# A transformer block with FP4 feed-forward: every batch in two halves of its queries, quantisation on one engine

**Trace summary.** The page is one execution under the profiler, slowest core; times in us unless marked ns, Lnnn a source line. Parts: engine busy times, 40 slices in busy tenths (PEclk is TensorE's granted clock), DMA queues, the critical chain, the costliest instruction groups (busy, mean ns, idle before and its releaser), DMA issues.

```text
span 314.1 us, 4458 instructions
## 1 busy us (share of the span) xinstructions
PE 235.3 (75%) x1485; PEld 100.6 (32%) x1485; DVE 203.8 (65%) x518; ACT 195.6 (62%) x297; POOL 106.3 (34%) x123
## 2 busy tenths in 40 slices
PE   8795988787388859778895798798959956642823
PEld 6352221121033312223331333254434523522522
DVE  4795146925926993637699956326954797889382
ACT  2338678777256756896884588959867963340510
POOL 2000012352622073213244474031443253465441
PEclk9979599999769998999999699979989989765765
DMA  7700000276400036620000446200000000000000
GB/s 190 190 0 3 0 2 1 83 136 175 81 0 0 2 86 130 145 44 4 0 0 13 132 74 164 56 11 0 10 0 10 3 9 0 8 18 0 19 8 17
DMA packets 18325, 14.34 MB, mean 46 GB/s; under 512 B 2478, under 2 KB 17776, under 8 KB 18288
## 3 DMA queue, kind: packets, MB, share of 16 engines
q1 hardware_dynamic: 16924, 13.82, 18.8%
q10 hardware_dynamic: 1376, 0.20, 0.4%
HBM read 8.25 MB, written 5.77 MB: 45 GB/s over the span
## 4 chain that ended last, share of the span: by engine, by line
PE 33%; DVE 29%; ACT 16%; issue 10%; DMA 4%; SPq 4%; POOL 3%; POOLq 0%; ACTq 0%; DVEq 0%
ACT probs L873 9%; PE ps_o L673 7%; PE scores L517 3%; PE scores L634 3%; DVE n L1194 3%; PE ps_t L693 3%; PE ps_o L683 3%; DVE qn L1117 2%; DVE hid L1232 2%; DVE amax L1111 2%; DVE hid L1231 2%; DVE n L1198 2%; DMA k_stack<-stack_scratch 2%; SPq L464 2%; DMA stack_scratch<-parts 2%
## 5 line engine op out<-in xcount | busy, mean ns | idle before, releaser
L873 ACT ACTIVATE probs<-scores 128x1024 f32<-128x1024 f32 x128 | 126.6, 1023 | 45.5 <-PE scores L634 37.9
L673 PE MATMUL ps_o<-probs,v_sb 128*32 128x512 f32 x384 | 54.9, 645 | 8.4 <-ACT oT L881 7.9
L634 PE MATMUL scores<-q_stack,k_stack 51*128 51x512 bf16 x192 | 35.1, 413 | 18.6 <-ACT probs L873 12.4
L1363 POOL TENSOR_TENSOR qr<-qn,qm 128x352 f32<-128x352 f32 (+3 forms) x23 | 23.3, 1015 | 45.3 <-DVE qm L1121 40.9
L1371 POOL TENSOR_TENSOR x<-ffn_out,x 128x128 f32<-128x128 f32 x16 | 7.8, 486 | 64.4 <-DVE ffn_out L1242 64.4
L634 PEld LDWEIGHTS scores<-q_stack,k_stack 51*128 51x128 bf16 x192 | 7.3, 95 | 52.5 <-ACT probs L873 32.0
L1332 POOL TENSOR_TENSOR rot_sq<-rot 128x512 f32<-128x512 f32 x6 | 6.2, 1040 | 52.6 <-DVE rot L1039 52.6
L1364 POOL TENSOR_TENSOR qr<-qr,qm 128x352 f32<-128x352 f32 (+3 forms) x23 | 23.1, 1005 | 1.8
L906 ACT ACTIVATE sig<-sig 128x352 f32<-128x352 f32 x16 | 7.9, 493 | 20.3 <-DVE sig L1215 20.3
L683 PE MATMUL ps_o<-probs,v_sb 128*32 128x256 f32 x256 | 18.8, 415 | 1.8 <-ACT oT L881 1.8
L747 PE MATMUL ps_f<-wd_T,hqT 128*128 128x128 f32 x90 | 17.6, 346 | 2.4 <-ACT hqT L887 2.1
(11 more groups left out here) (168 smaller groups left out, 459.0 us busy)
## 6 DMA issues: line engine op xcount, KB each, us to landing
stack_scratch<-parts SPq DMA_DIRECT2D x36, 128.0 KB, 2.3
q_stack<-stack_scratch SPq DMA_DIRECT2D x6, 384.0 KB, 5.6
k_stack<-stack_scratch SPq DMA_DIRECT2D x6, 384.0 KB, 5.6
x_sb<-in_L_attn_x SPq DMA_DIRECT2D x4, 256.0 KB, 6.8
out_dram<-x SPq DMA_DIRECT2D x16, 64.0 KB, 1.6
pick<-row_picks SPq DMA_DIRECT2D x1, 384.5 KB, 5.3
cos<-cos_rows SPq DMA_DIRECT2D x1, 256.0 KB, 4.1
sin<-sin_rows SPq DMA_DIRECT2D x1, 256.0 KB, 4.1
```

The source lines that it names most:

```text
L634: ins = pe.matmul(sc[:, j, i, :], head_rows(k_stack, b % 2, h, K_ROWS)[:, kt * P:(kt + 1) * P], head_rows(q_stack, b % 2, h, K_ROWS), star ...
L673: ins = pe.matmul(ps_o[32 * i:32 * i + 32, :], v_sb[:, b % 2, kt * H + 4 * g + i, :], probs[:, (2 * n + i // 2) % 4, i % 2, :], start=(kt ...
L873: act.activation(probs[:, n % 4], sc[:, j], ACT.Exp).then_inc(s_exp, 1)
L1363: link(pool.tensor_tensor(qr[:, 0:n], qn[:, slot, 0:n], qm[:, slot, 0:n], ALU.add))
```

**Starting point.**

| what | value |
|---|---|
| median of 3 runs | 316.55 us |
| the profiled execution: its time, its span | 315.92 us, 314.1 us |
| PE busy | 235.3 us (75%) |
| DVE busy | 203.8 us (65%) |
| ACT busy | 195.6 us (62%) |
| POOL busy | 106.3 us (34%) |
| granted TensorE clock, mean | 0.881 of full speed |

**Task.**

```python
mod = (silu(c) @ w_mod).reshape(4, 6, 1, 128)
sa, ca, ga, sb, cb, gb = (mod[:, i] for i in range(6))
ga, gb = sign(ga) * max(abs(ga), 0.25), sign(gb) * max(abs(gb), 0.25)      # sign(0) = 1
h = layernorm(x) * (1 + ca) + sa
q, k, v = heads(h @ w_qkv.T + b_qkv)
q, k = rms_norm(rope(q)) * q_gamma, rms_norm(rope(k)) * k_gamma
x = x + ga * (softmax(q @ k.T / sqrt(8)) @ v @ w_out.T + b_out)
h = layernorm(x) * (1 + cb) + sb
def fp4(a):          # in blocks of 16 along the last axis
    scale = max(max(abs(block)) / 6, 1e-12)
    return round_to_grid(block / scale) * scale        # 0 .5 1 1.5 2 3 4 6
hidden = silu(fp4(h) @ fp4(w_gate).T) * (fp4(h) @ fp4(w_up).T)
out = x + gb * (fp4(hidden) @ fp4(w_down).T)
```

**Modification.** All four batches become two jobs of 256 queries, so that the steps behind attention of the first half run while the second half is attended to. The feed-forward tiles have new ticks. The second part of each FP4 rounding moves from GpSimd to VectorE; the residual sums too, where they take the place of the multiplication by the gate, which is folded once per batch into w_out and w_down by GpSimd. The modulation rows are computed for four batches at once on 4 partitions and then spread over 128 by four matmuls. The feed-forward weights have a buffer of their own and are loaded at the start, quantised and turned during batch 0 and early batch 1. ScalarE takes the exponential of the gate from PSUM, and VectorE multiplies gate and up from PSUM. ScalarE comes to the copy of the attention output ahead of the exponential of the same tick.

```diff
-PROJECT = (5, 13)
-FIRST_PROJECT = (3, 7)
-TERMS, SQUARE, SUM_SQUARES, RMS, NORMALISE, SPLIT, PARTS = 1, 2, 5, 5, 8, 10, 5
-VALUES, FIRST_VALUES, BOUND, SPREAD = (22, 24), (9, 10), 16, 18
-PICK = 14, 16
-COPY, TURN, DIVIDE, C_TURN, C_COPY, PROJECT_OUT, GATE_A, RESIDUAL = range(8)
-LN2_STATS, LN2_RSTD, LN2_APPLY, XQ_SCALE, XQ_ROUND, XQ_TURN, XQ_COPY, FIRST, PITCH = range(8, 17)
-WHOLE = (0, 1, 1, 2, 2, 4, 5, 5, 8, 8, 9, 10, 13, 15, 16, 18, 8)
-BEFORE_LAST = (0, 1, 2, 2, 2, 4, 5, 7, 7, 7, 9, 13, 13, 15, 15, 18, 4)
-HALF_1 = (0, 1, 2, 4, 5, 6, 7, 7, 8, 8, 9, 12, 12, 14, 14, 18, 4)
-HALF_2 = (0, 1, 2, 3, 3, 6, 5, 7, 9, 10, 11, 12, 14, 14, 14, 14, 5)
-GATE_0, GATE_1, COPY_0, COPY_1, CAP, SIGMOID, HIDDEN, ROUND, H_TURN, H_COPY, DOWN, GATE_B, ADD, STORE = range(14)
-TILE = (1, 2, 1, 3, 4, 4, 6, 9, 12, 13, 14, 15, 16, 33)
-LATE_TILE = (1, 1, 0, 2, 4, 2, 4, 6, 10, 14, 13, 17, 19, 30)
-MOD_ROWS, CLEAR_SECOND, MOD_FINISH, BASE_0 = (1, 3, 5, 8), 9, 9, 21
-W_SCALE, W_ROUND, W_TURN, W_COPY = (21, 28, 29), (23, 25, 31), (8, 10, 11), (7, 10, 12)
+FIRST_PROJECT, FIRST_VALUES = (3, 7), (9, 10)
+PROJECT = (FIRST_PROJECT, (7, 13), (5, 13), (5, 13))
+FIRST_STEPS = (1, 2, 5, 5, 8, 10, 5)
+STEPS = (1, 3, 5, 5, 6, 9, 3)
+TERMS, SQUARE, SUM_SQUARES, RMS, NORMALISE, SPLIT, PARTS = range(7)
+VALUES = (FIRST_VALUES, (20, 31), (25, 25), (18, 19))
+PICK, BOUND = (14, 16), 16
+COPY, TURN, DIVIDE, C_TURN, C_COPY, PROJECT_OUT, RESIDUAL = range(7)
+LN2_STATS, LN2_RSTD, LN2_APPLY, QUANTISE, XQ_TURN, XQ_COPY, FIRST, PITCH = range(7, 15)
+FIRST_A = (0, 1, 2, 4, 5, 7, 8, 9, 9, 11, 12, 15, 17, 20, 8)
+FIRST_B = (0, 1, 2, 4, 4, 8, 7, 7, 8, 10, 10, 14, 17, 18, 8)
+HALF_A = (0, 1, 2, 3, 5, 6, 7, 8, 9, 9, 12, 13, 16, 18, 8)
+HALF_B = (0, 1, 2, 4, 4, 6, 7, 7, 8, 9, 12, 14, 15, 18, 8)
+LAST_A = (0, 2, 3, 3, 3, 6, 8, 8, 9, 9, 9, 14, 16, 18, 7)
+LAST_B = (0, 0, 1, 6, 3, 7, 7, 8, 9, 10, 12, 14, 15, 14, 7)
+UP, GATE, COPY_UP, EXP, CAP, SIGMOID, HIDDEN, H_TURN, H_COPY, DOWN, COPY_OUT, STORE = range(12)
+TILE = (0, 2, 0, 3, 4, 4, 6, 12, 13, 15, 15, 38)
+LATE_TILE = (2, 5, 3, 5, 2, 5, 7, 14, 13, 18, 22, 29)
+MOD_ROWS, MOD_SPREAD, CLEAR_SECOND, GATED_OUT, GATED_DOWN, BASE = 0, (4, 6, 7, 12), 8, 12, (30, 33), 20
+W_SCALE, W_TURN, W_COPY = (11, 15, 23), (15, 23, 31), (22, 28, 34)
...
-        jobs = [(b, 0, T) for b in range(B - 1)] + [(B - 1, 0, T // 2), (B - 1, T // 2, T // 2)]
+        jobs = [(b, t0, T // 2) for b in range(B) for t0 in (0, T // 2)]
         J = len(jobs)
-        stages = [WHOLE] * (B - 2) + [BEFORE_LAST, HALF_1, HALF_2]
+        stages = [FIRST_A, FIRST_B] + [HALF_A, HALF_B] * (B - 2) + [LAST_A, LAST_B]
...
+            sp.wait_ge(s_pads, 3)
+            for i, w in ((0, w_gate), (1, w_up)):
+                for n in range(NI):
+                    rows = min(P, I - n * P)
+                    at = (i * NI + n) * P
+                    sp.dma_start(ffn_rows[0:rows, at:at + C], w[n * P:n * P + rows, :]).then_inc(s_fw, 16)
+            sp.dma_start(ffn_rows[:, 2 * NI * P:2 * NI * P + I], w_down).then_inc(s_fw, 16)
...
+            def modulation_rows():
                 pe.wait_ge(s_wmod, 16)
+                pe.matmul(ps_f[0:B, :], sil[:, :], wmod[:, 2 * C:6 * C], start=True, stop=True).then_inc(s_m_full, 1)
+            def spread_rows(b):
+                pe.wait_ge(s_mod, 1)
+                pe.wait_ge(s_m_free, b + 1)
+                pe.matmul(ps_f[:, :], ident[0:B, b:b + 1].broadcast_to([B, P]), mod_rows[:, :, :].rearrange("b i c -> b (i c)"),
+                          start=True, stop=True).then_inc(s_m_full, 1)
...
+                half, g, kt = 2 * u // U, u * 2 // T % G, 2 * u % T + j
+                for i in range(4):
+                    h, at = 4 * g + i, i // 2 * (L // 2)
+                    ins = pe.matmul(sc[:, j, i % 2, at:at + L // 2],
+                                    head_rows(k_stack, b % 2, h, K_ROWS)[:, kt * P:(kt + 1) * P],
+                                    head_rows(q_stack, b % 2, h, K_ROWS)[:, half * (L // 2):(half + 1) * (L // 2)],
+                                    start=True, stop=True)
                 ins.then_inc(s_sc, 1)
...
+                pe.wait_ge(s_gated, 1)
                 for t in range(t0, t0 + nt):
-                    ins = pe.matmul(ps_t[:, t * P:(t + 1) * P], o_cT[:, t * P:(t + 1) * P], w_T[:, 3, :],
+                    ins = pe.matmul(ps_t[:, t * P:(t + 1) * P], o_cT[:, t * P:(t + 1) * P], w_gated[:, b, :],
...
-                    ins = pe.matmul(out_bank[:, 0:C], hqT[:, n, :], wd_T[:, n, :], start=(n == 0), stop=(n == NI - 1))
+                    ins = pe.matmul(out_bank[:, 0:C], hqT[:, n, :], wd_gated[:, f, n, :], start=(n == 0), stop=(n == NI - 1))
...
+            def copy_up(f, t):
+                act.wait_ge(s_u_full, T * f + t + 1)
+                if T * f + t >= 2:
+                    act.wait_ge(s_g_free, T * f + t - 1)
+                act.activation(up[:, t % 2], ffn_banks[f, "u", t][:, 0:I], ACT.Copy).then_inc(s_u_free, 1)
+            def gate_exp(f, t):
+                act.wait_ge(s_g_full, T * f + t + 1)
+                if T * f + t >= 2:
                     act.wait_ge(s_hid, T * f + t - 1)
+                act.activation(sig[:, t % 2], ffn_banks[f, "g", t][:, 0:I], ACT.Exp, scale=-1.0).then_inc(s_sig_e, 1)
...
             def mod_finish():
+                dve.wait_ge(s_m_full, 1)
+                rows = ps_f[0:B, :].rearrange("b (i c) -> b i c", i=4)
+                gates = rows[:, 0:4:3, :]
+                dve.tensor_scalar(mod_high[:, :, :], gates, 0.25, None, ALU.max)
+                dve.tensor_scalar(mod_rows[:, 2, :], rows[:, 2, :], 1.0, None, ALU.add)
+                dve.tensor_copy(mod_rows[:, 1, :], rows[:, 1, :])
+                link(dve.tensor_scalar(mod_low[:, :, :], gates, -0.25, None, ALU.min))
+                dve.scalar_tensor_tensor(mod_high[:, :, :], gates, 0.0, mod_high[:, :, :], ALU.is_ge, ALU.mult)
+                low = dve.scalar_tensor_tensor(mod_low[:, :, :], gates, 0.0, mod_low[:, :, :], ALU.is_lt, ALU.mult)
+                low.then_inc(s_m_free, 1)
+                dve.wait_ge(s_m_free, 1)
+                dve.tensor_tensor(mod_rows[:, 0:4:3, :], mod_high[:, :, :], mod_low[:, :, :], ALU.add).then_inc(s_mod, 1)
...
+            def quantise(dst, src, blocks):
                 n = blocks * QB
                 s3 = src.rearrange("p (b k) -> p b k", k=QB)
                 wide = lambda a: a.unsqueeze(2).broadcast_to([P, blocks, QB])
                 link(dve.tensor_scalar(bshrunk[:, 0:blocks], amax[:, 0:blocks], TIE_DOWN / 6.0, 1e-12 * TIE_DOWN,
                                        ALU.mult, ALU.max))
                 inverted = dve.reciprocal(brecip[:, 0:blocks], bshrunk[:, 0:blocks])
+                dve.tensor_scalar(bscale[:, 0:blocks], amax[:, 0:blocks], 1.0 / 6.0, 1e-12, ALU.mult, ALU.max)
                 link(inverted)
+                link(dve.tensor_tensor(qn[:, 0:n].rearrange("p (b k) -> p b k", k=QB), s3,
                                        wide(brecip[:, 0:blocks]), ALU.mult))
+                link(dve.tensor_scalar(qm[:, 0:n].bitcast(I32), qn[:, 0:n].bitcast(I32), EXP_MASK, None, ALU.bitwise_and))
+                link(dve.tensor_scalar(qm[:, 0:n], qm[:, 0:n], 1.0, HALF_STEP, ALU.max, ALU.mult))
+                link(dve.tensor_tensor(qr[:, 0:n], qn[:, 0:n], qm[:, 0:n], ALU.add))
+                link(dve.tensor_tensor(qr[:, 0:n], qr[:, 0:n], qm[:, 0:n], ALU.subtract))
+                dve.tensor_tensor(dst.rearrange("p (b k) -> p b k", k=QB), qr[:, 0:n].rearrange("p (b k) -> p b k", k=QB),
+                                  wide(bscale[:, 0:blocks]), ALU.mult).then_inc(s_qb, 1)
...
-            def gate_a(j):
+            def residual(j):
                 b, t0, nt = jobs[j]
+                if b >= X2S:
+                    dve.wait_ge(s_out[b % X2S], 16 * T * (b // X2S))
                 dve.wait_ge(s_t_full, t_use(j, "p") + 1)
                 at = slice(t0, t0 + nt)
-                dve.tensor_tensor(attn_out[:, at, :], ps_t[:, :].rearrange("p (t c) -> p t c", t=T)[:, at, :],
-                                  modb[:, b, 0, :].unsqueeze(1).broadcast_to([P, nt, C]), ALU.mult).then_inc(s_t_free, 1)
+                dve.wait_ge(s_xr, b + 1)
+                dve.tensor_tensor(x2[:, b % X2S, at, :], ps_t[:, :].rearrange("p (t c) -> p t c", t=T)[:, at, :],
+                                  x_sb[:, b, at, :], ALU.add).then_inc(s_t_free, 1)
...
+            def gate_times_up(f, t):
+                dve.wait_ge(s_u_free, T * f + t + 1)
+                dve.wait_ge(s_sig_e, T * f + t + 1)
+                dve.tensor_tensor(prod[:, t % 2], ffn_banks[f, "g", t][:, 0:I], up[:, t % 2], ALU.mult).then_inc(s_g_free, 1)
...
                 dve.wait_ge(s_sig, T * f + t + 1)
-                link(dve.tensor_tensor(hid[:, :], gu[:, t % 2, 0, :], sig[:, t % 2], ALU.mult))
-                dve.tensor_tensor(hid[:, :], gu[:, t % 2, 1, :], hid[:, :], ALU.mult).then_inc(s_hid, 1)
+                dve.wait_ge(s_g_free, T * f + t + 1)
```

(143 more changed lines are left out.)

265 lines of the change are left out of this document (88 added, 177 removed).

**Estimate beforehand.** It took no engine alone to bound the middle batches, and VectorE the tail; about 5 us at batch 1's start, nothing in batches 1 and 2, 6 to 8 in batch 3 and 6 in the tail made about 18, so 299 us (284 to 317).

**Outcome.** Change in run time: -7.9%.

The changed kernel takes 291.51 us (median of 4 runs, 290.05 to 293.38) against 316.52 us: a ratio of 0.921, 95% interval 0.9145 to 0.9279, so 25 us less. The profiled execution took 290.05 us, its span is 287.4 us (314.1 before).

The account below looks back on a forecast made before the run.

Parts of the forecast that it names:

- About 5 us at the start of batch 1: Start of batch 1: gate clamp on VectorE takes 2 us in place of 6, so the stacks land about 5 us sooner.
- Nothing in batches 1 and 2: Batches 1 and 2: no gain, since the added VectorE work eats the better balance.
- 6 to 8 us in batch 3: Batch 3: holds four feed-forward tiles in place of six, a gain of 6 to 8 us.
- 6 us in the tail: Tail behind attention, VectorE the limit: five feed-forward tiles in place of six, a gain of 6 us.
- VectorE at about 222 us: VectorE's busy time: about 222 us in place of 204, with added rounding, less clamp and shorter hidden multiplications.
- each tile's chain shorter by 1.5 us: Feed-forward tiles: a rounding step costs 0.54 us on VectorE, 1.0 on GpSimd, shortening each tile's chain by about 1.5 us.
- The way to the other side: Batches 1 and 2 grow 10 us each, batch 3 and tail give 15; about 322 us; slower by over 0.3%: chance 0.18.

**Why the prediction was right, and where it was not.**

The gain lies in batch 3 and in the tail behind attention (23.3 of the 26.7 us of span), and its main cause is that the feed-forward tiles run half a batch earlier: the tail now begins five roundings of hidden rows in place of seven and six down projections in place of eight. With the tiles put back to their late ticks and all else of the change kept, the kernel took 314.0 us in place of 291.5; with the rounding on GpSimd too, it took 310.1 in place of 300.5. So the early tiles are worth 22.5 or 9.6 us, by the engine that rounds. In batch 3 and the tail alone that is 26.0 or 14.4 us by the traces. Putting back batch 2's tiles alone gave 308.3 us, with 17.0 of the 19.9 us of added span in the tail. Whether other late ticks would suit the changed kernel better was not tried, so a part of the 22.5 us may be a poor fit of the old ticks.

The prediction, 299 us with a range of 284 to 317 us, had the direction and the place right; its sum of 18 us was too small. That it came as near as 7.5 us is partly luck: 5 us that it counted at the start of batch 1 did not come, and batch 3 and the tail gave 23.3 us in place of 12 to 14. Point by point:

- *About 5 us at the start of batch 1, since the clamp of the gates gets short.* Wrong step. The clamp did get short (seven operations of 0.27 to 0.41 us, 2.4 us in all and done by 35 us, in place of 50.4 to 57.2 us), and the wait for the keys' stack left the chain. But the transfers into that stack were issued only 2.4 us sooner (73.8 in place of 76.2 us), and batch 0 as a whole went from 54.2 to 54.7 us: its attention now ends 1.6 us later, since VectorE's work from 27.7 to 80 us rose from 27.3 to 35.3 us, with the rounding of weights and the first half's steps in it, and PE's from 40.7 to 45.6. The wait was not the only limit of the stage; the work moved into it took its place. The 1.5 us by which batch 1 starts sooner in the traces come from the 2.0 us by which the first exponential starts sooner, and these are no part of the change: the kernel before with only its rounding moved, whose prologue is the same, started at 27.7 us too.
- *Nothing in batches 1 and 2, where VectorE's added work eats the better balance.* Right, 117.3 us before and 115.5 after, and in kind too: with late tiles and the rounding on GpSimd these batches took 106.3 us, so the rest of the change makes 11.0 us of room, and the moved work takes most of it. The feared hold-up by VectorE did not come, though it was busy 46.7 us of 56.9 in batch 1 and 50.2 of 58.6 in batch 2.
- *6 to 8 us in batch 3, for four tiles in place of six.* Right in place, but mis-sized (11.3 us, 56.3 to 45.0), and the count was wrong: the traces show four roundings and four down projections in batch 3 before and after, and gate and up of five tiles and of four. With tiles and rounding both put back batch 3 took 52.8 us, with the tiles alone 52.3, with the rounding alone 47.7; with two roundings of tiles in it, it still took 45.0. So the place of the tiles matters there and not only their number; through which wait stays open, and the granted clock, 0.93 before and 1.00 after, may have a share.
- *6 us in the tail, which loses one tile at its pace.* Mis-sized, and the largest miss: 12.0 us measured. The step counted one tile less, six to five, which holds for the hidden rows begun there; but roundings fell from seven to five and down projections from eight to six. Two tiles at the predicted pace would be 12 us (an estimate). In VectorE's time it is 4.3 us less work and 7.7 us less idle time (17.5 to 9.8). With batch 2's tiles late the old counts come back, and the tail is 17.0 us longer than the changed kernel's: 7.2 us of VectorE's work and 9.8 us of idle time, as PE and VectorE take turns in waits of 3.9 to 5.3 us.
- *VectorE at about 222 us; each tile's chain shorter by 1.5 us.* The first came out, 222.3 us, but by luck in part: the terms named (204, 25 and 13 more, the clamp 4 less, the hidden multiplications some 5 less) give 233. Other operations beside GpSimd got shorter too, the two multiplications of the second norm from 16.9 to 9.8 us. The second was a reason and no term of the sum, and it holds at most where the tiles come early. The rounding moved to VectorE alone, in the kernel before, made it slower by 5.2 us (321.8 us); in the changed kernel with late tiles it cost 4.0 us (314.0 against 310.1). With early tiles it gained 9.0 us (300.5 to 291.5), but 4.6 of these were a queue on GpSimd in batch 0, where a weight's rounding stood ahead of a square that PE waited for, and the other 4.4 are not clear of the noise.
- *The way to the other side: 322 us, VectorE holding up the middle batches.* That time was reached by the kernel before with the rounding on VectorE alone, 321.8 us, but in its traced execution (317.6 us) it is the tail that is longer, by 5.4 us, and not the middle batches (55.3 and 61.3 us against 55.6 and 61.7).

The halves, the folded gates and the early weights together have no term in the sum. With late tiles and the rounding on GpSimd the changed kernel took 310.1 us, 6.5 us less than before, although PE waited 6.1 us in that queue of batch 0; from the start of batch 1 to the end it was 14.1 us shorter than before by the traces. How the three share this was not tried.

**What to carry to other kernels.**

Where several engines run fixed programs that wait for one another, a piece of work taken out of a tail can be worth more than its own busy time if the tail is partly idle: count every step of it that leaves the tail, and the waits that it takes part in, on both engines. A move of work between engines has no sign of its own; here the same rounding cost 4 us with late tiles and gained 9 us with early ones, and half of that gain came from one queue that has nothing to do with the tiles. So time a move together with the order of work that it is meant for, and look for the stage that the difference lies in. And a wait that ends a stage last is worth only what the next latest limit of that stage leaves, above all when the same change moves new work into the stage.

**What the runs showed of the hardware.**

The multiplication `n<-x,mv,modb` on VectorE (128x128, two tensors from SBUF) slowed down beside GpSimd. Its rows in the kernel before, after, and with the rounding of activations and hidden rows back on GpSimd:

```profile
L1194 DVE SCALAR_TENSOR_TENSOR n<-x,mv,modb 128x128 f32<-128x128 f32 x16 | 9.5, 646 | 0.3 <-ACT rstd L830 0.3
```

```profile
L1193 DVE SCALAR_TENSOR_TENSOR n<-x,mv,modb 128x128 f32<-128x128 f32 x16 | 4.9, 345 | 0.2 <-ACT rstd L831 0.2
```

```profile
L1204 DVE SCALAR_TENSOR_TENSOR n<-x,mv,modb 128x128 f32<-128x128 f32 x16 | 10.2, 676 | 0.2 <-ACT rstd L831 0.2
```

Before, single ones took from 341 to 1096 ns. The Trainium skill, page "SBUF — State Buffer", section "Who interferes with whom", says that a VectorE instruction with two SBUF inputs contends with a GpSimd instruction that reads SBUF, and calls the port pair that the two share an exclusive lock. The rows agree: 646 and 676 ns with GpSimd rounding, 345 ns without. In the kernel before, the nine that took 543 to 1096 ns all overlapped a GpSimd operation, and the four with none beside them took 341 to 345 ns.

The granted clock of TensorE differed in the prologue between kernels whose prologue is the same: from 20 us to 27.7 us its mean was 1.00 of full speed (2.4 GHz) in the changed kernel and 0.56, so mostly at the lower level of 1.2 GHz, with the late tiles, though PE had been busy 5.4 and 5.8 us of the 8 us before. The first exponential came at 28.0 and at 29.6 us. Such 2 us have to be taken out before stages of two traces are compared.
